# A second causal attention with its scores made twice and its row maxima moved by single-element copies

### Which function is being tuned?

```python
x = x + _L0_attn_b_ref(_layernorm(x, axis=-1), Wq, Wk, Wv, Wo)

def _L0_attn_b_ref(x, Wq, Wk, Wv, Wo):            # 16 heads of 16, B = 2, T = 512, D = 256
    q = (x @ Wq.T).reshape(B, T, NH, hd).transpose(0, 2, 1, 3)
    k = (x @ Wk.T).reshape(B, T, NH, hd).transpose(0, 2, 1, 3)
    v = (x @ Wv.T).reshape(B, T, NH, hd).transpose(0, 2, 1, 3)
    att = jnp.einsum('bhtd,bhsd->bhts', q, k) / jnp.sqrt(jnp.asarray(hd, x.dtype))
    att = att + jnp.triu(jnp.full((T, T), neg), k=1)
    w = jax.nn.softmax(att, axis=-1)
    z = jnp.einsum('bhts,bhsd->bhtd', w, v).transpose(0, 2, 1, 3).reshape(B, T, D)
    return z @ Wo.T
```

### What does the change do?

Norm and attention become one phase. For each head, q and k are copied by six DMAs into stacked rows, (high, low, high) against (high, high, low), so that one matmul with 48 rows makes a split product. Scores are made a first time with queries on the partitions, and only for the row maximum, three heads ahead. GpSimd splits the negated maximum into two parts, and eight DMAs of 128 single 4-byte elements move these from a column on 128 partitions into rows 48 and 49 of the stacked queries, against rows of ones in the keys. The scores are then made a second time, keys on the partitions and the maximum already subtracted. Their FP32 exponentials are used as they lie, as the weights of the products with the values (16 columns and one of ones, which gives the row sum). The division is left to the end, for four heads at a time. Projections of the second batch entry and output projections are placed between heads.

```diff
-GROUP = 4
-GROUPS = MHA_HEADS // GROUP
...
-DIAG = P + MHA_D
-HALF_COLS = MHA_HALF * DIAG
+MHA_GROUP = 4
+MHA_GROUPS = MHA_HEADS // MHA_GROUP
+MHA_UNITS = BATCH * MHA_HEADS
+MHA_ROWS, MHA_SHIFTED = 3 * MHA_D, 3 * MHA_D + 2
+MHA_LEAD = 3
+V_COLS = MHA_D + 1
...
+MHA_X = [("qk", 0, 0), ("v", 0, 0), ("qk", 1, 0), ("qk", 1, 1), ("qk", 1, 2), ("qk", 1, 3), ("v", 1, 0), ("v", 1, 1),
+         ("z", 0, 0), ("z", 0, 1), ("o", 0, 0), ("o", 0, 1), ("z", 1, 0), ("z", 1, 1), ("o", 1, 0)]
+MHA_X_AT = dict(zip((1, 3, 5, 7, 9, 11, 12, 18, 20, 22, 27), MHA_X[2:13]))
...
+        S, T = [c.ps(ctx, f"{name}_S{n}") for n in range(2)], [c.ps(ctx, f"{name}_T{n}") for n in range(2)]
+        O, X, R = [c.ps(ctx, f"{name}_O{n}") for n in range(2)], c.ps(ctx, f"{name}_X"), c.ps(ctx, f"{name}_R")
...
+        def unit(u):
+            b, h = divmod(u, MHA_HEADS)
+            return b, h, 64 * (h % 2), h // 2
+        def stack(sp, u):
+            b, h, base, pair = unit(u)
+            q, rows_of, toks = 2 * (h // MHA_HALF), slice(MHA_D * (h % MHA_HALF), MHA_D * (h % MHA_HALF) + MHA_D), \
+                slice(b * SEQ, (b + 1) * SEQ)
+            sp.wait_ge(lo_done.sem, lo_done.at(4 * b + q + 2))
+            sp.wait_ge(ones_done.sem, ones_done.at(2 * (2 * b + h // MHA_HALF + 1)))
+            for dst, n, blocks in ((qs, q, (d_hi, d_lo, d_hi)), (ks, q + 1, (d_hi, d_hi, d_lo))):
+                for i, src in enumerate(blocks):
+                    sp.dma_start(dst[base + i * MHA_D:base + (i + 1) * MHA_D, pair, toks].bitcast(F32),
+                                 src[rows_of, n, toks].bitcast(F32)).then_inc(stack_in[u % 8].sem, 16)
...
+        def scores(pe, u, i):
+            b, h, base, pair = unit(u)
+            t, e = QT - 1 - i, QT * u + i
+            if i == 0:
+                pe.wait_ge(stack_in[u % 8].sem, stack_in[u % 8].at(96 * (u // 8 + 1)))
+            pe.wait_ge(maxed.sem, maxed.at(e - 1))
+            w = max(256, P * (t + 1))
+            pe.matmul(S[e % 2][:, 0:w], qs[base:base + MHA_ROWS, pair, b * SEQ + t * P:b * SEQ + (t + 1) * P],
+                      ks[base:base + MHA_ROWS, pair, b * SEQ:b * SEQ + w], start=True, stop=False, skip_group_check=True)
+            pe.matmul(S[e % 2][:, t * P:(t + 1) * P], eye16[:, :], mask16[:, :], start=False, stop=True,
+                      skip_group_check=True).then_inc(scored.sem, 1)
+        def maximum(dve, u, i):
+            t, e = QT - 1 - i, QT * u + i
+            dve.wait_ge(scored.sem, scored.at(e + 1))
+            dve.tensor_reduce(negmax[:, u, t:t + 1], S[e % 2][:, 0:P * (t + 1)], AX_X, ALU.max, negate=True
+                              ).then_inc(maxed.sem, 1)
+        def split_shift(pool, u):
+            pool.wait_ge(maxed.sem, maxed.at(QT * (u + 1)))
+            pool.tensor_copy(shift[:, u, 0:QT], negmax[:, u, :]).then_inc(shift_hi.sem, 1)
+            pool.wait_ge(shift_hi.sem, shift_hi.at(u + 1))
+            pool.tensor_tensor(shift[:, u, QT:2 * QT], negmax[:, u, :], shift[:, u, 0:QT].bitcast(F32), ALU.subtract
+                               ).then_inc(shift_lo.sem, 1)
+        def place_rows(sp, u):
+            b, h, base, pair = unit(u)
+            sp.wait_ge(shift_lo.sem, shift_lo.at(u + 1))
+            for n in range(2):
+                for t in range(QT):
+                    row = slice(base + MHA_ROWS + n, base + MHA_ROWS + n + 1)
+                    sp.dma_start(qs[row, pair, b * SEQ + t * P:b * SEQ + (t + 1) * P].bitcast(F32),
+                                 shift[:, u, n * QT + t:n * QT + t + 1].bitcast(F32), allow_slow_non_contiguous=True
+                                 ).then_inc(rows_in[u % 4].sem, 16)
+        def rescore(pe, u, kt):
+            b, h, base, pair = unit(u)
+            if kt == 0:
+                pe.wait_ge(rows_in[u % 4].sem, rows_in[u % 4].at(128 * (u // 4 + 1)))
+            pe.wait_ge(exped.sem, exped.at(QT * u + kt - 1))
+            q0 = min(kt * P, SEQ - 256)
+            pe.matmul(T[kt % 2][:, 0:SEQ - q0], ks[base:base + MHA_SHIFTED, pair, b * SEQ + kt * P:b * SEQ + (kt + 1) * P],
+                      qs[base:base + MHA_SHIFTED, pair, b * SEQ + q0:(b + 1) * SEQ], start=True, stop=False,
+                      skip_group_check=True)
+            pe.matmul(T[kt % 2][:, kt * P - q0:(kt + 1) * P - q0], mask16[:, :], eye16[:, :], start=False, stop=True,
+                      skip_group_check=True).then_inc(rescored.sem, 1)
+        def prob_part(u, kt, t0, t1):
+            first = P * (kt * QT - kt * (kt - 1) // 2)
+            return prob[u % 2][:, first + (t0 - kt) * P:first + (t1 - kt) * P]
+        def exp(act, u, kt):
+            act.wait_ge(rescored.sem, rescored.at(QT * u + kt + 1))
+            act.wait_ge(pv_done.sem, pv_done.at(u - 1))
+            q0 = min(kt * P, SEQ - 256)
+            act.activation(prob_part(u, kt, kt, QT), T[kt % 2][:, kt * P - q0:SEQ - q0], ACT.Exp
+                           ).then_inc(exped.sem, 1)
...
+        def values(pe, u, t):
+            b, h = divmod(u, MHA_HEADS)
+            g, j = divmod(u, MHA_GROUP)
+            if t == 0:
+                pe.wait_ge(exped.sem, exped.at(QT * (u + 1)))
+                pe.wait_ge(v_done.sem, v_done.at(2 * (b + 1)))
+                if j == 0:
+                    pe.wait_ge(z_done.sem, z_done.at(g - 1))
+            for kt in range(t + 1):
+                ins = pe.matmul(outputs(g)[:, t, j, :], prob_part(u, kt, t, t + 1), v[:, QT * b + kt, h, :],
+                                start=kt == 0, stop=kt == t, skip_group_check=True)
+            if t == QT - 1:
+                ins.then_inc(pv_done.sem, 1)
...
+        def divide(dve, g):
+            b, n = divmod(g, MHA_GROUPS)
+            dve.wait_ge(pv_done.sem, pv_done.at(MHA_GROUP * (g + 1)))
+            dve.wait_ge(z_turned.sem, z_turned.at(2 * b + n // 2 - 1))
+            dve.wait_ge(z_done.sem, z_done.at(g))
+            dve.reciprocal(rinv[:, :, :], outputs(g)[:, :, :, MHA_D]).then_inc(o_inverted.sem, 1)
+            dve.wait_ge(o_inverted.sem, o_inverted.at(g + 1))
+            cols = slice(n * MHA_GROUP * MHA_D, (n + 1) * MHA_GROUP * MHA_D)
+            dve.tensor_tensor(z[:, :, cols].rearrange("p t (h d) -> p t h d", d=MHA_D), outputs(g)[:, :, :, 0:MHA_D],
+                              rinv[:, :, :].unsqueeze(3).broadcast_to([P, QT, MHA_GROUP, MHA_D]), ALU.mult
+                              ).then_inc(z_done.sem, 1)
...
+                for u in range(MHA_HALF):
+                    stack(sp, u)
+                for u in range(MHA_UNITS):
+                    place_rows(sp, u)
+                    if u >= 2 and u + 6 < MHA_UNITS:
+                        stack(sp, u + 6)
...
+                norm.turn(pe, 0)
+                job_pe(pe, ("qk", 0, 0))
+                job_pe(pe, ("qk", 0, 1))
+                norm.turn(pe, 1)
+                job_pe(pe, ("qk", 0, 2))
+                job_pe(pe, ("qk", 0, 3))
+                job_pe(pe, ("v", 0, 0))
+                job_pe(pe, ("v", 0, 1))
+                pe.wait_ge(tables.sem, tables.at(32))
+                pe.wait_ge(norm.lo_done.sem, norm.lo_done.at(KT * BATCH))
+                for u in range(MHA_LEAD):
+                    for i in range(QT):
+                        scores(pe, u, i)
+                pe.wait_ge(lo_done.sem, lo_done.at(4))
+                pe.wait_ge(v_done.sem, v_done.at(2))
+                for u in range(MHA_UNITS):
...
+                        if u + MHA_LEAD < MHA_UNITS:
+                            scores(pe, u + MHA_LEAD, t)
+                        rescore(pe, u, t)
+                        if u >= 1:
+                            values(pe, u - 1, t)
+                        if t == 1 and u in MHA_X_AT:
+                            job_pe(pe, MHA_X_AT[u])
+                for t in range(QT):
+                    values(pe, MHA_UNITS - 1, t)
+                job_pe(pe, ("z", 1, 1))
+                job_pe(pe, ("o", 1, 0))
+                job_pe(pe, ("o", 1, 1))
...
+                for u in range(MHA_UNITS):
+                    job = MHA_X_AT[u] if u in MHA_X_AT else None
...
+                        exp(act, u, t)
+                        if t == 2 and job and job[0] in ("qk", "v", "z"):
+                            {"qk": qk_act, "v": v_act, "z": z_act}[job[0]](act, *job[1:])
+                z_act(act, 1, 1)
...
+                for u in range(MHA_UNITS):
+                    split_shift(pool, u)
...
-        norm_phase(c, "bn", c.x, False)
```

More of the change, by code:

```diff
@@ new lines, with __init__, part, moments @@
+MHA_X_AT = dict(zip((1, 3, 5, 7, 9, 11, 12, 18, 20, 22, 27), MHA_X[2:13]))
+class MhaNorm:
+    def __init__(self, c, ctx, name, banks, xn):
+        sb = lambda n, s: c.sb(ctx, f"{name}_{n}", s)
+        sem = lambda n: c.sem(ctx, f"{name}_{n}")
+        self.c, self.banks, self.xn = c, banks, xn
+        self.stats, self.mv = sb("stats", [P, TILES, 6]), sb("mv", [P, TILES, 2])
+        self.sd, self.rstd = sb("sd", [P, TILES]), sb("rstd", [P, TILES])
```

(208 more changed lines are left out.)

118 lines of the change are left out of this document (37 added, 81 removed).

### Where does the old version spend its time?

How to read it: one execution, slowest core, us unless ns; L and a number is a source line. 1 busy time by engine, 2 the same in 40 slices (tenths; PEclk the granted TensorE clock), 3 DMA queues, 4 the chain that set the end, 5 groups by cost and what they waited for, 6 DMA issues and landing times. The chain is left out here.

```text
span 2634.6 us, 48739 instructions
## 1 busy us (share of the span) xinstructions
PE 2442.0 (93%) x14504; PEld 2055.1 (78%) x14504; DVE 1856.9 (70%) x3953; ACT 1529.2 (58%) x3729; POOL 1345.9 (51%) x1362
## 2 busy tenths in 40 slices
PE   5899999779999999789996999978999999969998
PEld 2788888668888888678885676757888888858887
DVE  5788888778888888645555465677888888755555
ACT  2566666467877787433332454557878777623333
POOL 1566666367767676223333333448767676413232
PEclk8899999889999999889998798989999999979999
DMA  1000000100101000033331000010000000023332
GB/s 35 12 11 10 13 9 10 40 13 21 33 1 33 1 24 1 14 102 104 111 107 51 1 1 1 0 42 19 25 17 19 16 21 3 1 67 110 109 108 86
DMA packets 100587, 92.46 MB, mean 35 GB/s; under 512 B 12050, under 2 KB 90178, under 8 KB 100420
## 3 DMA queue, kind: packets, MB, share of 16 engines
q1 hardware_dynamic: 100420, 90.45, 11.1%
HBM read 89.09 MB, written 1.32 MB: 34 GB/s over the span
## 5 line engine op out<-in xcount | busy, mean ns | idle before, releaser
L286 POOL TENSOR_TENSOR f0g_prob<-f0g_prob,f0g_rinv 128x128 f32<-128x128 f32 (+3 forms) x256 | 230.5, 901 | 134.6 <-DVE f0g_rinv L279 128.8
L286 POOL TENSOR_TENSOR f1g_prob<-f1g_prob,f1g_rinv 128x128 f32<-128x128 f32 (+3 forms) x256 | 230.7, 901 | 134.2 <-DVE f1g_rinv L279 128.6
L1737 POOL TENSOR_TENSOR f1e_scaled<-f1e_gate,f1e_weight 128x512 f32<-128x512 f32 x66 | 85.4, 1294 | 239.8 <-ACT f1e_gate L1724 236.8
L1737 POOL TENSOR_TENSOR f0e_scaled<-f0e_gate,f0e_weight 128x512 f32<-128x512 f32 x66 | 85.4, 1294 | 239.7 <-ACT f0e_gate L1724 236.7
L286 POOL TENSOR_TENSOR a_prob<-a_prob,a_rinv 128x512 f32<-128x512 f32 x128 | 133.3, 1041 | 132.8 <-DVE a_rinv L279 129.9
L307 ACT CAST f0g_pt_hi<-f0g_T 128x128 fp32r<-128x128 f32 (+3 forms) x256 | 109.4, 428 | 90.1 <-PE f0g_T L293 89.8
L286 POOL TENSOR_TENSOR b_prob<-b_prob,b_rinv 128x128 f32<-128x128 f32 (+3 forms) x128 | 91.9, 721 | 135.9 <-DVE b_rinv L279 135.8
L307 ACT CAST f1g_pt_hi<-f1g_T 128x128 fp32r<-128x128 f32 (+3 forms) x256 | 109.4, 428 | 89.3 <-PE f1g_T L293 88.9
L263 DVE TENSOR_REDUCE f0g_negmax<-f0g_S 128x1 f32<-128x128 f32 (+3 forms) x256 | 124.0, 484 | 44.9 <-PE f0g_S L258 44.7
L263 DVE TENSOR_REDUCE f1g_negmax<-f1g_S 128x1 f32<-128x128 f32 (+3 forms) x256 | 124.0, 484 | 44.7 <-PE f1g_S L258 44.6
L273 ACT ACTIVATE f1g_prob<-f1g_S,f1g_negmax 128x128 f32<-128x128 f32 (+3 forms) x256 | 136.1, 532 | 25.6 <-DVE f1g_negmax L263 22.4
(11 more groups left out here) (522 smaller groups left out, 9709.4 us busy)
## 6 DMA issues: line engine op xcount, KB each, us to landing
f0e_weight<-w_table SPq DMA_DIRECT2D x33, 512.0 KB, 3.7
f1e_weight<-w_table SPq DMA_DIRECT2D x33, 512.0 KB, 3.6
hT<-in_L_ffn_Wo SPq DMA_DIRECT2D x64, 128.0 KB, 2.1
f0g_wq_raw<-in_L_ffn_Wq SPq DMA_DIRECT2D x32, 128.0 KB, 2.3
f0m_raw<-in_L_ffn_Wg SPq DMA_DIRECT2D x32, 128.0 KB, 2.1
f0m_raw<-in_L_ffn_Wu SPq DMA_DIRECT2D x32, 128.0 KB, 2.3
f0m_raw<-in_L_ffn_Wd SPq DMA_DIRECT2D x32, 128.0 KB, 2.2
f1g_wq_raw<-in_L_ffn_Wq SPq DMA_DIRECT2D x32, 128.0 KB, 2.3
```

The costliest lines, as they stand in the source:

```text
L286: pool.tensor_tensor(part, part, self.rinv[:, n].broadcast_to([P, w]), ALU.mult).then_inc(self.normed.sem, 1)
L1737: pool.tensor_tensor(scaled[half][:, :], gate[half][:, :], weight[slot][:, half * 512:half * 512 + 512], ALU.mult).then_inc(weighed.sem, 1)
```

### What were the times without the change?

| | |
|---|---|
| median of 3 runs | 2635.46 us (2629.44 to 2635.83) |
| the profiled execution's own time | 2636.34 us |
| its span in the trace | 2634.6 us |
| TensorE matmul busy over the span | 2442.0 us (93%) |
| TensorE weight loads | 2055.1 us (78%) |
| VectorE | 1856.9 us (70%) |
| ScalarE | 1529.2 us (58%) |
| GpSimd | 1345.9 us (51%) |
| DMA engines, share of 16 over the span | 11.1% |

### Faster or slower?

The kernel now needs 3.8% more time.

The changed kernel takes 2733.98 us (median of four runs, 2729.95 to 2738.56), against 2635.64 for the kernel before beside it: a ratio of 1.0378, 95% interval 1.0353 to 1.0403, 98 us slower. The forecast was 2590. The profiled execution took 2731.92 us and its span is 2729.8.

A forecast was written before the change was run, and what follows sets the result against it. SyncE's DMA issue was to bound the attention: about 15 us lead-in, 228 of issue and about 12 at the end make 255 instead of 312, or 2580; 10 added for waits gives 2590 us, 2540 to 2680 (8 in 10).

The forecast's parts named there:

- 4 to 5 us of TensorE a head: Second attention: TensorE's new products, about 7.7 us a head by old mean times, overlap into 4 to 5, down from 6.41.
- the issue of the copies: SyncE's DMA queue in the attention: 14 copies a head issued in order, 7.1 us a head, 228 us in all.
- 10 short products: TensorE's new work in each head: these beside 8 products and 8 masks, about 7.7 us together before overlap.
- slow copies: SyncE's queue: single-element copies take 0.8 us each instead of 0.51, 74 us more, about 2655; slower overall given 0.24.
- 255 us instead of 312: Norm and attention stage: about 15 us lead-in, 228 of issue and about 12 at the end, 55 us less than before.
- 0.51 us an issue: SyncE's queue: neighbouring issues stand this far apart, so 14 copies cost 7.1 us a head.
- The single elements themselves: Copies of the maxima: expected to keep up with the issue; a copy of 256 single elements landed after 2.0 us.

### Why was the prediction wrong?

**The main cause is TensorE's clock.** In the changed attention TensorE runs without a gap, but at a granted clock of 0.50 (1.2 GHz), and needs 10.42 us a head; before, undisturbed heads ran at 1.00 and took 6.41. The change's own products were also seen at 1.00: with 12 dense matmuls added to each head the clock came and went, and a head at 1.00 took 8.98 us, 3.1 of them for the dense matmuls. That leaves about 5.9 us for the products that take 10.42 at 0.50.

The single-element copies don't hold the clock: with them left out it stayed at 0.51 and the time at 2717.6 us (ratio 1.0325). The products do. With the exponentials streamed past the values, all 128 rows and columns of the array used and the copies kept, the loop's mean clock was 0.88 and the kernel took 2646.5 us, against 2734.0 for the change: 87 us of the 98 lost. Without the copies as well it was 1.00, and the kernel took 2523.8 us (ratio 0.9588, interval 0.9570 to 0.9606). These two gains are not the clock's alone, since the filled products also follow each other closer at the same clock (0.32 against 0.43 us behind a score product of 512 columns).

**The step that failed: 4 to 5 us of TensorE a head.** The forecast set TensorE's work at 4 to 5 us a head, below the issue of the copies, which it made the bound. TensorE took 10.42 us and was the bound itself. The estimate came from mean times of the kernel before, overlapped as they overlapped there, and so took that stage's clock of 0.85 with it. The clock is most of the miss. The amount of work was sized too low as well: about 5.9 us even at 1.00. One reason can be read in the trace: the 10 products with the values are FP32 and two instructions each, some 0.11 us apiece at 1.00, 2.2 us a head; the forecast counted 10 short products. Nothing in the forecast's range allowed for a lower clock; the only danger it named was slow copies. (Its 255 us instead of 312 are 57 us less, not 55, which changes nothing.)

**Few rows alone don't lower the clock.** The kernel before made its scores with only 32 rows, 12 of some 38 matmuls a head, and its undisturbed heads ran at 1.00 (the whole stage at 0.85):

```profile
L53 PE MATMUL b_S<-b_qk_hi 32*128 32x512 f32 x32 | 18.1, 566 | 0.4 <-ACT b_prob L273 0.4
```

So the clock belongs to the whole mix of products. The change took products with 128 rows and up to 512 columns out of it, those with the values, and the turns. That this is why the clock fell fits all runs, but no run put them back by themselves.

**What did not hold the clock down.** A burst of dense products right ahead of the loop reached 1.00, 6 to 9 us behind its end the loop was at 0.50, and from 15 us behind it at 0.51 on average, with TensorE busy throughout (2744.7 us in one run). So neither the first wait of 19.2 us nor a cold start is the cause.

**Beside the Trainium skill.** Its page "TensorE: Matmul & The Clock Gate" (Part 1: The HAM clock gate) has two clocks, 1.2 and 2.4 GHz, and sets them by how busy the engine has been recently. The two levels agree with the rows, 0.50 and 1.00. Read with the profile's busy time the rule does not: TensorE is busy for all of 310 us at 0.51. By that rule the loop would have run at 2.4 GHz; the measurement decides.

**The issue of the copies was mis-sized as well, but did not bind.** The forecast took 0.51 us an issue from loads of weights and made it the bound, 7.1 us a head. The copies within SBUF are issued 0.63 to 0.64 us apart, so 14 of them cost 8.97 us a head, as the run with filled products shows, where they do bind: with the copies kept it was 122.7 us slower than without them. In the changed kernel the queue waited 68.3 us for the maxima instead. The single elements themselves were judged rightly: eight copies of 128 take 5.03 us to issue, no more each than copies of 2 KB rows, and land after 2.0 us.

**So two steps were wrong, and both on the same side.** Even at a high clock the change would not have won, since the issue then takes over. The filled products with the copies took 2646.5 us against 2631.7 for the kernel before beside it (ratio 1.0052, interval 1.0033 to 1.0071). For the change's own products our estimate is about 2670: 26 heads at 8.97 us and six, for which only the rows of maxima are left to issue, at 5.9, instead of 32 at 10.42. The forecast of 2590 needed the clock and the 0.51 us both.

**What stays open.** Which property of the products lowers the clock is not settled. The filled run changes the rows of the score products and the columns of the values together, and with the rows also the tile that is read and the numbers in it. With the columns alone widened the clock came and went (0.50 and 1.00 in different stretches, 2599 to 2664 us), so they take part, in a kernel that streams the exponentials. In the change itself the exponentials are full weights of 128 rows and columns, and only 17 columns stream past them. Whether that, with its many weight loads, holds the clock was not separated: streaming the exponentials nearly halved the time of the weight loads, but brought in weights of 17 columns, and the profiled loop stood at 0.53. At a steady high clock the change's own products were never seen, only in stretches between dense matmuls.

### What carries over to other kernels?

Fewer and smaller products are not cheaper by the durations of the old ones: look at the granted clock of the stage that the durations come from, and ask whether the new mix still fills the array as the old one did. Where TensorE has no gap and stands at 0.50, look at its products first: here neither leaving out the copies nor a burst ahead of the loop raised the loop's clock. And count the issues of a DMA queue with the interval of copies of the same kind, here 0.63 us within SBUF against 0.51 for loads.

### What was not expected of the hardware?

TensorE stayed at a granted clock of 0.50 to 0.54 for 310 us while busy without a gap. With the exponentials streamed it stood at 0.53 in the two traces, and products of the same number and length as there, but with all rows and columns used, ran at 1.00 throughout. And dense products between the narrow ones (12 of 512 columns a head) brought it to 0.59 on average, in turns of 0.93 and 0.50, which cost 112 us instead of winning any.
